# A two-layer transformer kernel on one core: the second norm and the turn of the gated values half a step later, the quantised input turned inside the W2 product

## What was changed

The turn of the second norm (`turn(b2_, XL)`), its copy with scale and bias on ScalarE, the two halves of the W1 product and of gelu, and the two halves of the W2 product come one half step later. The turn of the quantised input (`turn(b2_, XN1)`) keeps its slot, but now stands in front of the second half of the W2 product in the same slot, and the addition of the residual to that product follows one slot later on VectorE. The gate and up products keep their slots. The transposes of the quantised gated values (`FH`), the product with `WFD` and what follows it come one half step later.

```diff
--- before.py
+++ after.py
@@ -656,7 +656,7 @@
                         yield
                     act.wait_ge(s.ct1_psum, past.ct1_psum + 1)
                     act.activation(CT1[:, :], PS[:, b0_, :], ACT.Copy).then_inc(s.ct1_ready, 1)
-                    for _ in range(4):
+                    for _ in range(5):
                         yield
                     act.wait_ge(s.hl_psum, past.hl_psum + 1)
                     act.activation(HT0[:, :], PS[:, b2_, :], ACT.Identity, scale=LG2[:, 0:1],
@@ -668,9 +668,7 @@
                             .then_inc(s.gelu_done, 1)
                         if c % 2 == 1:
                             yield
-                    for _ in range(2):
-                        yield
-
+                    yield
                     act.wait_ge(s.xqt_psum, past.xqt_psum + 1)
                     act.activation(XQT[:, :], PS[:, b2_, :], ACT.Copy).then_inc(s.xqt_ready, 1)
                     yield
@@ -683,7 +681,7 @@
                             .then_inc(s.ftanh_done, 1)
                         yield
                         yield
-                    for _ in range(q_steps(FH_PARTS) + 1):
+                    for _ in range(q_steps(FH_PARTS) + 2):
                         yield
                     for c, (a, n) in enumerate(FCH):
                         act.wait_ge(s.fht_psum, past.fht_psum + c + 1)
@@ -1270,7 +1268,7 @@
                         last = pe.matmul(PS[:, b1b, t * P:(t + 1) * P], CT1[:, t * P:(t + 1) * P], WPR[:, :],
                                          start=True, stop=True)
                     last.then_inc(s.out1_psum, 1)
-                    for _ in range(3):
+                    for _ in range(4):
                         yield
                     pe.wait_ge(s.ln_done1, past.ln_done1 + 3)
                     turn(b2_, XL).then_inc(s.hl_psum, 1)
@@ -1288,13 +1286,12 @@
                     for t in range(NT):
                         if t == NT // 2:
                             yield
+                            pe.wait_ge(s.xq_ready, past.xq_ready + 1)
+                            turn(b2_, XN1).then_inc(s.xqt_psum, 1)
                         for c in range(4):
                             last = pe.matmul(PS[:, b1b, t * P:(t + 1) * P], GT[:, c, t * P:(t + 1) * P],
                                              W2[:, c, :], start=(c == 0), stop=(c == 3))
                     last.then_inc(s.ff2_psum, 1)
-                    yield
-                    pe.wait_ge(s.xq_ready, past.xq_ready + 1)
-                    turn(b2_, XN1).then_inc(s.xqt_psum, 1)
                     yield
                     for t in range(NT):
                         pe.wait_ge(s.xqt_ready, past.xqt_ready + 1)
```

## The computation

```python
xn = layernorm(x)
s  = attention(xn)        # 16 query heads, 4 key heads, rms norm and rope on q and k
g  = silu(moe(xn))        # 16 experts, 4 of them per token, and a shared one
x  = x + s * g            # layer 0

xn = layernorm(x)
h  = layernorm(xn, ln1)                      # layer 1: attention over windows of 64 tokens
r  = blended_windows(h) @ wproj + bproj + xn
s  = gelu(layernorm(r, ln2) @ w1 + b1) @ w2 + b2 + r
q  = fp4(xn)                                 # blocks of 16, quantised and scaled back
g  = silu(fp4(silu(q @ wg.T) * (q @ wu.T)) @ wd.T)
x  = x + s * g
```

## The kernel as it stood

| what | value |
|---|---|
| time, median of 3 runs | 3773.68 us (3772.06 to 3773.8) |
| profiled execution, its own time | 3774.98 us |
| its span in the profile | 3773.2 us |
| TensorE (PE) busy | 3386.8 us, 90% |
| VectorE (DVE) busy | 2681.4 us, 71% |
| ScalarE (ACT) busy | 2115.1 us, 56% |
| GpSimd (POOL) busy | 949.1 us, 25% |
| chain that ended last | PE 60%, DVE 25%, issue 8%, ACT 5%, POOL 2% |
| mean granted TensorE clock | 0.964 |

### Its profile

How to read it: one execution, slowest core, us unless ns; L and a number is a source line. 1 busy time by engine, 2 the same in 40 slices (tenths; PEclk the granted TensorE clock), 3 DMA queues, 4 the chain that set the end, 5 groups by cost and what they waited for, 6 DMA issues and landing times.

```text
span 3773.2 us, 79321 instructions
## 1 busy us (share of the span) xinstructions
PE 3386.8 (90%) x29449; PEld 2277.9 (60%) x29449; DVE 2681.4 (71%) x5933; ACT 2115.1 (56%) x4817; POOL 949.1 (25%) x1246
## 2 busy tenths in 40 slices
PE   6989899998989989898998999989899898999975
PEld 3566565665656656665665656656565665656644
DVE  6667777767777687777767777677776777777654
ACT  4657475564746646475564746647465474755622
POOL 4140503205041140403205041150502305032010
PEclk8999999999999999999999999999999999999976
DMA  2000000000000000000000000000000000000000
GB/s 69 16 15 5 26 5 24 10 9 25 2 24 10 21 13 2 27 7 24 10 8 26 2 23 10 16 18 2 24 10 24 9 5 26 5 24 7 13 15 4
DMA packets 53321, 57.38 MB, mean 15 GB/s; under 512 B 8848, under 2 KB 35280, under 8 KB 52944
## 3 DMA queue, kind: packets, MB, share of 16 engines
q1 hardware_dynamic: 52944, 52.30, 4.6%
HBM read 47.56 MB, written 4.72 MB: 14 GB/s over the span
## 4 chain that ended last, share of the span: by engine, by line
PE 60%; DVE 25%; issue 8%; ACT 5%; POOL 2%; DMA 0%; DVEq 0%; SPq 0%; ACTq 0%; POOLq 0%
PE PS L1080 12%; PE PS L1087 9%; PE PS L1105 9%; PE PS L1228 4%; PE PS L1254 4%; DVE NMX L820 3%; PE PS L1239 3%; PE PS L1137 2%; DVE ATT L843 2%; DVE ATT L845 2%; DVE KP L313 2%; PE PS L1174 2%; PE PS L1292 2%; ACT ATT L561 2%; PE PS L1114 2%
## 5 line engine op out<-in xcount | busy, mean ns | idle before, releaser
L561 ACT ACTIVATE ATT<-PS,NMX 128x512 f32<-128x512 f32 x1024 | 694.9, 683 | 523.6 <-DVE NMX L820 521.9
L820 DVE TENSOR_REDUCE NMX<-PS 128x1 f32<-128x512 f32 x1024 | 650.3, 676 | 377.3 <-PE PS L1080 377.2
L1087 PEld LDWEIGHTS PS<-ID,ATT 128*128 128x128 f32 x4096 | 443.2, 142 | 381.1 <-issue 381.1
L1080 PE MATMUL PS<-QKT 64*128 64x512 f32 x2048 | 591.9, 653 | 74.6 <-ACT ATT L561 63.1
L1087 PE MATMUL PS<-ID,ATT 128*128 128x128 f32 x4096 | 564.3, 281 | 0.0
L1105 PE MATMUL PS<-ATT,VE 128*64 128x128 f32 x8192 | 554.8, 277 | 3.3 <-DVE CXT L812 3.3
L491 POOL COPY GSIL<-REC 128x512 f32<-128x512 f32 x128 | 78.5, 613 | 1851.0 <-DVE REC L817 1851.0
L1105 PEld LDWEIGHTS PS<-ATT,VE 128*64 128x64 f32 x8192 | 438.8, 137 | 59.0 <-issue 55.4
L569 ACT ACTIVATE ATT<-PS 128x512 f32<-128x512 f32 x768 | 428.8, 598 | 0.0
L933 DVE TENSOR_REDUCE MX<-PS 128x8 f32<-128x512 f32 x192 | 132.8, 692 | 251.1 <-PE PS L1228 250.0
L1080 PEld LDWEIGHTS PS<-QKT 64*128 64x128 f32 x2048 | 161.1, 188 | 241.4 <-ACT ATT L561 119.1
(11 more groups left out here) (189 smaller groups left out, 5676.4 us busy)
## 6 DMA issues: line engine op xcount, KB each, us to landing
X<-in_x SPq DMA_DIRECT2D x32, 256.0 KB, 3.0
X<-weights SPq DMA_DIRECT2D x64, 128.0 KB, 2.9
XN<-weights SPq DMA_DIRECT2D x64, 128.0 KB, 2.9
GSIL<-weights SPq DMA_DIRECT2D x64, 128.0 KB, 2.9
R<-weights SPq DMA_DIRECT2D x64, 128.0 KB, 3.0
out<-X1B SPq DMA_DIRECT2D x16, 256.0 KB, 2.4
WQKV<-in_wqkv SPq DMA_DIRECT2D x1, 768.0 KB, 7.1
WG<-in_wg_t SPq DMA_DIRECT2D x1, 576.0 KB, 4.8
```

Of the source, the lines that this page charges most:

```text
L561: act.activation(PR[:, u % NP, :], PS[:, plan.bank("scores", u), :], ACT.Exp, bias=NMX[:, u:u + 1], accum_out=SUM[:, u:u + 1]).then_inc(s. ...
L820: dv.tensor_reduce(NMX[:, u:u + 1], PS[:, plan.bank("scores", u), :], AX.X, ALU.max, negate=True).then_inc(s.neg_max, 1)
L1080: pe.matmul(PS[:, banks[half], :], QKT[rows, g, j % 2, t * P:(t + 1) * P], QKT[rows, g, 2, :], start=True, stop=True).then_inc(s.s_psum, 1)
L1087: last = pe.transpose(PS[:, bank, k * P:(k + 1) * P], PR[:, v % NP, k * P:(k + 1) * P], ID[:, :])
```

## Expected

TensorE was taken to set the time in nearly every stage, waiting on VectorE at the two changed places. Loss 3.5 less gain 2.5 us, over 15 passes, adds 15 us to 3774: 3790 us, range 3755 to 3825.

## On the chip

The edit hardly moved the run time (+0.48%).

The changed kernel takes 3790.22 us, median of 5 runs (3789.29 to 3792.19), beside 3773.43 us for the kernel before (5 runs): a ratio of 1.0048, 95% interval 1.0034 to 1.0062. It is slower by 16.8 us. The profiled execution took 3789.29 us, its span is 3787.5 us, 14.3 us more than before.

What follows compares the result with a forecast made beforehand.

Steps and rivals of the forecast that it cites:

- The gated values, 2.5 us a pass: Wait before the gated values' turn: next scores fill it, gaining 2.0 us; clock staying up, 1 to 2 more; 2.5 taken.
- The norm and gelu, 3.5 us a pass: Second norm's turn through gelu: last gelu ends near 1746.5, not 1740.9; step 31 starts about 3.5 us late each pass.
- take back about 2 us: During the later gelu chain, TensorE does about 2 us of work that before came later.
- the wrong releaser: After the second norm's turn, TensorE soon waits for spread reciprocals, which GpSimd delivers at 1734.4 whatever TensorE does.
- The table loads, "above all": On ScalarE, gelu's halves straddle step 29's exponentials: four table loads instead of two, 2 x 1.28 = 2.6 us more.
- The clock at the norm and gelu: At the second norm and gelu, TensorE's clock might also fall: some weight, no size given.
- The way to the other side: Clock stays 1.00 at the gated values (4 us gained), gelu chain costs only 2.5 us: 3751 us; faster given 0.22.

## Review

### Why the prediction was right

3790 us were forecast and 3790.22 us measured. The main cause of the slowdown is the later norm and gelu: put alone they make the kernel 1.35% slower (about 51 us), while the later turn of the gated values alone makes it 0.79% faster (about 30 us). The loss is mainly ScalarE's chain of gelu, which now stands behind and astride attention steps' exponentials. In passes with TensorE's granted clock at 1.00 throughout, the stretch that holds them, from the attention's output product to the first gate product, takes 31.4 us and before 28.4; without the two table loads that the change adds to each pass it takes 30.0. That the sum came out within 1 us is luck: it took the loss 2.3 us too small (52.5 and not 54.8) and the gain 3.5 us too small (37.5 and not 41.0), which nearly cancels, and the kernel before by itself took between 3765 and 3779 us over the runs.

**The gated values, 2.5 us a pass.** The forecast said that the next pass's scores would move into the wait, worth 2.0 us, and that the shorter gap might keep TensorE's clock up. Measured: 41.0 us over 14 passes, 2.9 us each. The wait fell from 3.3 to 2.2 us, and behind it the clock stayed at 1.00 in 10 of 14 passes, where twelve transposes take 1.53 us; before they took 1.9 to 2.8 us in each of the 14.

**The norm and gelu, 3.5 us a pass.** Measured: 3.65 us in 15 passes. The forecast summed ScalarE's instructions and put the last gelu 5.6 us later, counted from the exponentials of attention step 28, behind which the norm's copy now falls; in the pass read it came 5.7 us later (12.3 us behind the first of them, not 6.6). The forecast let TensorE take back about 2 us with work that used to come later. It took back 2.3 us in this pass, but only 1.0 us of it by such work, a product with the values that now stands ahead of the W2 product. Another 0.75 us is a wait that is gone: the quantised input is now turned inside the W2 product, and its copy is ready before the first gate product asks for it. This the forecast didn't count, and no run has this part of the change alone. Most of the rest is that the W2 product starts right behind gelu, where before it stood 0.4 us behind transposes. The wait that was removed (1.9 us a pass on the norm) came back as one of 2.4 us at the turn of the reciprocals of the softmax sums. There the forecast named the wrong releaser: it said that the reciprocals, delivered by GpSimd, would come last, but they were there 0.8 us earlier, and the turn waited for the PSUM bank that step 28's first exponential frees. Behind both stands VectorE, whose order of work sets when the reciprocals and the row maximum of that exponential are there.

**The table loads, "above all".** The forecast put two loads more into ScalarE's chain, 2 x 1.28 us a pass. The loads are there (15 more ahead of gelu, 15 more ahead of the exponentials), but only one of them lengthens the chain by its whole 1.28 us, the one ahead of the second pair of gelus; the one between the two pairs ends only 0.17 us after the row maximum that the exponentials behind it need (1746.15 and 1745.98). With tanh in place of gelu for two of four chunks, which takes two loads a pass away (the one ahead of the second pair and the one behind it) and keeps the order of all else, the place of the norm and gelu lost 27.4 us and not 54.8: 1.8 us a pass less. With the clock at 1.00 in both it is 1.4 us a pass (31.4 and 30.0 us); the rest goes with a clock that is low less often or for less of the path. In the whole time this did not show at first (1.0052 beside 1.0048), since the clock then fell behind the wait of the gated values in 13 of 14 passes: that place gave back 14.3 us and not 41.0. With that wait filled by useless transposes, removing the loads took the ratio to the kernel before from 1.0041 to 0.9964, 29 us. So the loads were to cost 2.6 us and cost 1.4 us of the 3.65 us a pass, and about 0.7 us is the clock (below). The other 1.5 us are put down to what the chain holds besides: the norm's copy behind step 28's exponentials, and step 29's exponentials between gelu's halves. That part is read from the timelines; no run took it away.

The Trainium skill, in "ScalarE: Activation LUTs", section "Table sets: the hidden batching unit", says that gelu sits in another set than exp, and tanh in exp's; the trace agrees, with a load of 1.283 us at each turn between gelu and the exponentials and none between exponentials and tanh. The same page of the Trainium skill, section "What ACT_TABLE_LOAD costs", adds a drain of about 1.38 us to each load, 2.66 us in all. Here no drain is seen: in the run without the added loads a load starts 0.02 us after the end of the instruction ahead of it (1740.47 and 1740.45), and the gelu behind it 0.01 us after the load's end (1741.76 and 1741.75). The measurement decides: 1.28 us.

**The clock at the norm and gelu.** The forecast gave some weight to a clock that falls there too. It fell: the first W1 products took 3.0 to 3.7 us in most passes, before 1.9 to 2.4 us. This costs less than it takes, since gelu's chain on ScalarE is the path for the most part. With the wait in front of these products filled by useless transposes they took 1.99 us, and the W2 product was ready to start 12.0 us behind step 28's first exponential in every pass; in the changed kernel it was 0.64 us later in the mean of the first 14 passes. With one pass in which the W2 product itself was slow (3.68 us and not 2.05), the low clock makes about 0.64 x 14 + 1.6 = 10.6 of the 54.8 us, a term that the forecast named but put at nothing in its sum. Filling that wait did not gain it: the kernel became slower still (1.0115), since the low clock moved behind the longer wait on gelu, where the W2 product took 3.4 to 3.7 us in 13 of 15 passes, and from there to later places.

**The way to the other side** (4 us gained at the gated values, 2.5 us lost at gelu) did not happen with the change as it is. Without the two loads and with the wait of the gated values filled it nearly did: 3.4 us gained, 2.0 us lost, 0.36% faster than before.

What stays open is why the same wait of 2.2 us at the gated values leaves the clock up in 10 of 14 passes of the changed kernel and in at most one of 14 without the added loads. The instructions around the wait are the same.

### What to carry to other kernels

When two streams of work share ScalarE, look at which functions meet in its order, not only at which waits go: moving one stream by half a step can put the other's exponentials between two gelus and double the table loads between them (two to four a pass here). A wait on the busiest partner is not removed by running ahead of it; find what that partner will deliver next, and when. Judge an edit place by place in the two traces, since a gain in one place may be eaten by a lower clock in another.

### What the runs showed of the hardware

TensorE's granted clock turned out a cost of its own: idle waits of 2.2 to 3.3 us were followed by 1.2 GHz for several us in some passes and not in others, and one kernel's runs spread from 3804 to 3827 us with mean clocks from 0.969 to 0.959. About 2 us of useless transposes in the wait of the gated values kept the clock at 1.00 behind it in all of the first 14 passes; the same filler at the first place only moved the low clock to the next wait.
